# Fewer idle transposes between the first turns of W and x, and W's third chunk turned ahead of batch 1's x

## The chip, the cores and the metric

The kernel runs on one core of one Trainium2 chip. The metric is the device time of that core in microseconds (us), from one execution of the whole program; three executions are known for the kernel before. The engines are TensorE (PE; its weight loads are listed apart, as PEld), VectorE (DVE), ScalarE (ACT), GpSimd (POOL) and SyncE (SP), whose queue here issues nearly all transfers from DRAM.

## The reference: what is computed

Two conditional linear layers with residuals, over x of 8 batches x 256 rows x 1024 columns, all float32:

```python
# layer 0, per batch b: W is [1024, 1024], mask[b] is [1024, 1024] of int32
output = einsum('bsi,oi->bso', x, W) + bias
diff   = einsum('bsi,bio->bso', x, 2 * mask - 1)
h      = x + output + diff * coeff[b]
# layer 1: one of 8 weights [1024, 1024] is picked for each batch
out    = h + einsum('bsi,boi->bso', h, weight[ids[b]])
```

For a batch the first layer is thus one product of x with a matrix M[b] = W^T + I + coeff[b] * (2 * mask[b] - 1), plus a bias, and the second one product of h with w^T + I. The kernel builds these matrices and splits each float32 factor into a rounded part (hi) and a rest (lo), so that a product costs three matmuls: hi*hi, hi*lo and lo*hi.

## The kernel before

**Tiles and stages.** M[b] is handled in 8 chunks of 128 rows of the contraction index. For a chunk: SP loads the mask chunk (512 KB); ACT turns it into signs (`sign`, L609); DVE makes mask * coeff + WT (`add_sum`, L795); ACT rounds that to M_hi (`round_M`, L624); DVE subtracts to get M_lo (`rest_M`, L803); PE runs the products of the chunk (`first(n)`, L469; `rest(k)` for the second half of a chunk of batch 1). WT, the transposed W with 1 added on the diagonal, is needed by every sum. It is made once, in the opening: SP loads W in 8 column chunks (`load_W`), POOL adds the identity on the diagonal block (L387), PE transposes the chunk block by block (`turn_W(k)`, L443), the diagonal block last since it waits for POOL (`W_diag_added`), and ACT copies the turned chunk to SBUF (`copy_WT(k)`, L604). x of a batch comes in two halves; for the first batches PE transposes each (`turn_x(b, half)`, L464), ACT rounds the result (`round_x`, L649) and DVE makes the rest (`rest_x`, L820).

**Order.** Everything is written out by hand, one program per engine, each in its own fixed order, tied by semaphores. No scheduler reorders anything. In the opening, batches 0 and 1 go side by side: the running number n of a chunk stands for (batch, chunk) in the order (0,0), (0,1), (1,0), (0,2), (1,1), (0,3), (1,2), (0,4) and so on for 16 chunks. So `first(0)` and `first(1)` need batch 0's x alone, and `first(2)` is the first that needs batch 1's x. On PE the turns of W and x stand between the `first` calls. On ACT the order in the part that matters here is copy_WT(0), round_x(0,0), round_M(0), copy_WT(1), sign(1), sign(2), round_M(1), round_x(1,0), round_M(2), copy_WT(2), sign(3), sign(4), sign(5), round_M(3), round_M(4), copy_WT(3). SP issues mask chunk n, from n = 6 on, once M of chunk n - 6 is done, since six mask buffers are used in turn (`load_mask`, L247).

**Places in PSUM.** `turn_W` writes turn_ps; `turn_x(0,0)` and `turn_x(1,0)` write second_ps, and need only the earlier x to be taken out; a later turn into turn_ps waits until the one before it there was taken out (`turn_ps_free`).

**Idle transposes.** `keep_busy(count)` (L426) issues `count` transposes of the identity into first_ps that nobody reads. 20 stand ahead of turn_W(0), and more between the first turns. They wait for nothing but their place in PE's order.

Of the kernel before, what the change touches and what calls it, by code (L numbers as in the profile page):

```python
# [35 lines left out]
def build(nc, x, coeff, ids, mask, W, bias, weight, out):  # L36
# [18 lines left out]
    with ExitStack() as ctx:  # L55
# [75 lines left out]
        def chunk_of(n):  # L131
            return OPENING[n] if n < OPEN else (n // K, n % K)
# [27 lines left out]
        def M_hi_place(b, k):  # L160
            return M_place(b, k, M_hi, h_hi, w_hi_right)

        def M_lo_place(b, k):
            return M_place(b, k, M_lo, h_lo, w_lo_right)
# [35 lines left out]
        def x_arrives(b, half):  # L200
            return natural[:, :ST, half * HALF:(half + 1) * HALF] if b == 1 else x_nat[:, half, :, :]
# [11 lines left out]
        def half_count(b, half):  # L213
            return 2 * half + b if b < 2 else 2 * b + half

        def turned_x(b, half):
            banks = second_ps[:, :, :] if b < 2 and half == 0 else turn_ps[:, :, :]
            return banks.rearrange("p n (k s) -> p (n k) s", s=S)

        def turned_W(k):  # L220
            return turn_ps[:, :, :].rearrange("p n c -> p (n c)")
# [200 lines left out]
        def _(pe):  # L422
            def keep_busy(count):

                for _ in range(count):
                    nc.tensor.transpose(first_ps[:, 0, :P], ident[:, :], ident[:, :])  # L426

            def turn_ps_free(turn):
                place = TURNS.index(turn)
                if place:  # L430
                    kind, number = TURNS[place - 1][0], TURNS[place - 1][1:]
                    if kind == "x":
                        pe.wait_ge(x_done, half_count(int(number[0]), int(number[1])) + 1)
                    else:
                        pe.wait_ge(WT_done, int(number) + 1)

            def turn_W(k):
                pe.wait_ge(W_loaded[k], DMA)
                turn_ps_free(f"W{k}")
                for t in [t for t in range(K) if t != k] + [k]:  # L440
                    if t == k:
                        pe.wait_ge(W_diag_added, k + 1)
                    done = nc.tensor.transpose(turned_W(k)[:, t * P:(t + 1) * P],  # L443
                                               W_nat[:, k, t * P:(t + 1) * P], ident[:, :])
                done.then_inc(W_turned, 1)

            def turn_x(b, half):
                if b == 1:
                    pe.wait_ge(x_staged[half], DMA)
                else:  # L450
                    pe.wait_ge(x_loaded[half], DMA * max(b, 1))
                n = half_count(b, half)
                if b < 2 and half:
                    turn_ps_free(f"x{b}{half}")
                elif n == 1:
                    pe.wait_ge(x_done, 1)
                elif n == 4:

                    pe.wait_ge(h_done, 2 * K)
                elif b == 2:  # L460
                    pe.wait_ge(x_done, n)
                for k in range(K // 2):
                    for s in range(ST):
                        done = nc.tensor.transpose(turned_x(b, half)[:, k, s * P:(s + 1) * P],  # L464
                                                   x_arrives(b, half)[:, s, k * P:(k + 1) * P], ident[:, :])
                done.then_inc(x_turned, 1)
# [5 lines left out]
            def products_high_first(n):  # L472
                b, k = chunk_of(n)
                hi, lo = x_part(x_hi, h_hi, b), x_part(x_lo, h_lo, b)
                (_, M_h), (_, M_l) = M_hi_place(b, k)[0], M_lo_place(b, k)[0]
                pe.wait_ge(M_hi_done, n + 1)
                if k == 0:
                    pe.wait_ge(x_hi_done, half_count(b, 0) + 1)
                for u in range(M_h.shape[1]):
                    product(b, k, u, 0, M_h[:, u, :], hi[:, k, :], 0, 2)  # L480
                pe.wait_ge(M_done, n + 1)
                for u in range(M_h.shape[1]):
                    product(b, k, u, 1, M_l[:, u, :], hi[:, k, :], 0, 2)
                if k == 0:
                    pe.wait_ge(x_done, half_count(b, 0) + 1)
                for u in range(M_h.shape[1]):
                    done = product(b, k, u, 2, M_h[:, u, :], lo[:, k, :], 0, 2)
                return done

            def products(b, k, parts_hi, parts_lo):  # L490
                hi, lo = x_part(x_hi, h_hi, b), x_part(x_lo, h_lo, b)
                (u0, M_h), (_, M_l) = parts_hi, parts_lo
                order = range(M_h.shape[1])
                if b == 2 and k == 0:

                    order = [4, 5, 6, 7, 0, 1, 2, 3]
                for v in order:
                    u = u0 + v
                    if b >= 2 and k == 0 and u % 2 == 0:

                        if b > 2:
                            pe.wait_ge(h_done, K * (b - 1) + u + 2)
                        elif u < 4:
                            pe.wait_ge(out_taken, 3 + u // 2)
                    for j, (left, right) in enumerate(((M_h[:, v, :], lo[:, k, :]), (M_h[:, v, :], hi[:, k, :]),
                                                       (M_l[:, v, :], hi[:, k, :]))):
                        done = product(b, k, u, j, left, right, 0, 2)
                return done

            def first(n):  # L510
                b, k = chunk_of(n)
                if n in HIGH_FIRST:
                    products_high_first(n).then_inc(first_done, 1)
                    return
                if k % 4 == 0:
                    pe.wait_ge(x_done, half_count(b, k // 4) + 1)
                pe.wait_ge(M_done, n + 1)
                products(b, k, M_hi_place(b, k)[0], M_lo_place(b, k)[0]).then_inc(first_done, 1)
# [25 lines left out]
            pe.wait_ge(ident_steps, 2)  # L544
            keep_busy(20)
            turn_W(0)
            keep_busy(11)
            turn_x(0, 0)
            keep_busy(6)
            turn_W(1)  # L550
            keep_busy(2)
            first(0)
            turn_x(1, 0)
            turn_W(2)
            first(1)
            first(2)
            turn_W(3)
# [230 lines left out]
        def _(dve):  # L788
# [9 lines left out]
            def rest_M(n):  # L798
                b, k = chunk_of(n)
                dve.wait_ge(M_hi_done, n + 1)  # L800
                whole = by_quadrant(mask_place(n)[0].bitcast(F32))
                for (u0, part), (_, rounded) in zip(M_lo_place(b, k), M_hi_place(b, k)):
                    done = nc.vector.tensor_tensor(  # L803
                        part.rearrange("p u (a j) -> p a u j", j=SQ), whole[:, :, u0:u0 + part.shape[1], :],
                        rounded.rearrange("p u (a j) -> p a u j", j=SQ).bitcast(F32), ALU.subtract)
                done.then_inc(M_done, 1)
# [148 lines left out]
```

## Time and profile before

| what | value |
|---|---|
| median of 3 executions | 392.59 us (391.84 to 393.45) |
| profiled execution, its own time | 391.91 us |
| its span, first to last instruction | 390.1 us |
| PE busy | 380.9 us, 98% of the span, 2455 matmuls |
| DVE busy | 346.9 us, 89% |
| ACT busy | 258.2 us, 66% |
| POOL busy | 84.9 us, 22% |
| chain that ended last | PE 84%, DVE 6%, DMA 4%, ACT 2% |
| bytes moved | 88.59 MB, mean 227 GB/s |

The profile is one execution. Busy shares are of the span of 390.1 us; 1.8 us of the execution's own time lie outside the span. The chain that ended last is followed back from the last instruction to what released it, and so on. In a timeline row the first number is the start in us from the span's start, the second how long the row's instructions ran in all, and what stands in brackets is the idle time of that engine ahead of the row and what ended it. Matmuls overlap in the pipeline, so that a row's length is a little more than the distance from its start to the next start.

### The profile page before, as it was taken

To read this page: it belongs to the slowest core of one execution; us is meant where nothing else is said; L and a number is where in the kernel's file an instruction comes from. 1 tells how busy PE (TensorE), PEld (TensorE's weight loads), DVE (VectorE), ACT (ScalarE), POOL (GpSimd) and SP (SyncE) were. 2 spreads that over 40 slices of the span, in tenths; PEclk is the share of its full clock that TensorE was granted. 3 is DMA by queue.
4 is the path that set the end of the run, shared out by engine and by line. 5 is a ranking of instruction groups with operands and counts; after the bars stand their busy time and mean duration, and the time that the engine had idled before them with its cause. 6 is when DMAs were issued, how large, how long until landed. Compare 5 with 4: busy or idle time off the path is not lost.

```text
span 390.1 us, 7300 instructions
## 1 busy us (share of the span) xinstructions
PE 380.9 (98%) x2455; PEld 347.8 (89%) x2455; DVE 346.9 (89%) x339; ACT 258.2 (66%) x321; POOL 84.9 (22%) x95
## 2 busy tenths in 40 slices
PE   8999999999999999999999999999999999999996
PEld 8989899888899999999999999999999999999885
DVE  0889999889999999999999999999999999998930
ACT  3998797655676765686576767667665785755521
POOL 1111253642022130403004030312004030131000
PEclk9999999999999999999999999999999999999999
DMA  7999976788978999798998889788978789545411
GB/s 246 373 347 303 269 244 182 223 246 243 285 176 233 246 267 251 200 243 238 255 232 218 259 246 250 200 238 249 256 195 255 227 237 254 156 136 164 136 54 54
DMA packets 104408, 88.59 MB, mean 227 GB/s; under 512 B 49586, under 2 KB 90546, under 8 KB 104370
## 3 DMA queue, kind: packets, MB, share of 16 engines
q1 hardware_dynamic: 99618, 79.21, 75.1%
q10 hardware_dynamic: 4752, 8.92, 6.4%
q8 instruction: 19, 0.31, 0.3%
q14 instruction: 19, 0.16, 0.1%
HBM read 79.70 MB, written 8.39 MB: 226 GB/s over the span
## 4 chain that ended last, share of the span: by engine, by line
PE 84%; DVE 6%; DMA 4%; ACT 2%; issue 1%; POOL 1%; SPq 0%; ACTq 0%; POOLq 0%
PE second_ps L540 39%; PE first_ps L469 36%; PE turn_ps L469 3%; PE first_ps L540 3%; DMA natural<-in_mask_Bx4096x_ik_dram 3%; DMA masks<-in_mask_Bx4096x_ik_dram 2%; PE first_ps L426 1%; PE second_ps L469 1%; DVE M_lo L803 1%; DVE masks L795 1%; DVE h_lo L803 1%; DVE natural L795 1%; POOL w_lo_left L180 1%; DVE natural L811 1%; DVE h_lo L820 1%
## 5 line engine op out<-in xcount | busy, mean ns | idle before, releaser
L469 PE MATMUL first_ps<-x_lo,M_hi 128*128 128x256 f32 x416 | 115.5, 283 | 0.8 <-DVE M_lo L803 0.8
L469 PE MATMUL first_ps<-x_hi,M_hi 128*128 128x256 f32 x416 | 115.6, 283 | 0.3 <-ACT M_hi L624 0.3
L469 PE MATMUL first_ps<-x_hi,M_lo 128*128 128x256 f32 x416 | 115.6, 283 | 0.2 <-DVE M_lo L803 0.2
L624 ACT CAST M_hi<-masks 128x1024 fp32r<-128x1024 f32 (+1 forms) x57 | 57.5, 1010 | 67.2 <-DVE masks L795 54.8
L795 DVE SCALAR_TENSOR_TENSOR masks<-masks,coeffs,WT 128x1024 f32<-128x1024 f32 x60 | 77.6, 1295 | 15.3 <-ACT WT L604 9.1
L372 POOL TENSOR_TENSOR natural<-natural,ident 32x128 f32<-32x128 f32 x62 | 37.4, 603 | 200.1 <-DVE masks L795 159.0
L469 PEld LDWEIGHTS first_ps<-x_lo,M_hi 128*128 128x128 f32 x416 | 78.7, 192 | 2.0 <-DVE M_lo L803 1.0
L469 PEld LDWEIGHTS first_ps<-x_hi,M_hi 128*128 128x128 f32 x416 | 78.7, 192 | 1.5 <-ACT M_hi L624 0.5
L469 PEld LDWEIGHTS first_ps<-x_hi,M_lo 128*128 128x128 f32 x416 | 78.7, 192 | 0.5 <-DVE M_lo L803 0.4
L811 DVE STREAM_TRANSPOSE natural<-natural 128x1024 f32<-128x1024 f32 x62 | 76.3, 1235 | 1.2 <-POOL natural L372 1.0
L803 DVE TENSOR_TENSOR M_lo<-masks,M_hi 128x1024 fp32r<-128x1024 f32 (+1 forms) x57 | 68.3, 1198 | 2.6 <-ACT M_hi L624 2.6
L609 ACT ACTIVATE masks<-masks 128x1024 f32<-128x1024 int32 x60 | 62.7, 1055 | 5.7 <-DMA masks<-in_mask_Bx4096x_ik_dram 5.2
L540 PE MATMUL second_ps<-w_hi_right,h_lo 128*128 128x512 f32 x112 | 43.7, 390 | 0.0
L540 PE MATMUL second_ps<-w_hi_left,h_lo 128*128 128x512 f32 x112 | 43.7, 390 | 0.0
L540 PE MATMUL second_ps<-w_hi_left,h_hi 128*128 128x512 f32 x112 | 43.7, 390 | 0.0
L540 PE MATMUL second_ps<-w_hi_right,h_hi 128*128 128x512 f32 x112 | 43.7, 390 | 0.0
L540 PE MATMUL second_ps<-w_lo_left,h_hi 128*128 128x512 f32 x112 | 43.6, 389 | 0.0
L540 PE MATMUL second_ps<-w_lo_right,h_hi 128*128 128x512 f32 x112 | 43.6, 389 | 0.0
L639 ACT CAST w_hi_right<-natural 128x1024 fp32r<-128x1024 f32 x32 | 33.4, 1052 | 10.5 <-PE turn_ps L469 4.2
L639 ACT CAST w_hi_left<-natural 128x1024 fp32r<-128x1024 f32 x30 | 31.5, 1050 | 12.8 <-DVE natural L811 11.6
L180 DVE TENSOR_TENSOR w_lo_right<-natural,w_hi_right 128x1024 fp32r<-128x1024 f32 x24 | 32.3, 1344 | 2.7 <-ACT w_hi_right L639 2.7
L180 DVE TENSOR_TENSOR w_lo_left<-natural,w_hi_left 128x1024 fp32r<-128x1024 f32 x23 | 29.2, 1269 | 0.3 <-ACT w_hi_left L639 0.2
(97 smaller groups left out, 570.6 us busy)
## 6 DMA issues: line engine op xcount, KB each, us to landing
natural<-in_L_cond_weight_dram SPq DMA_DIRECT2D x248, 128.0 KB, 3.4
masks<-in_mask_Bx4096x_ik_dram SPq DMA_DIRECT2D x59, 512.0 KB, 5.0
out_dram<-out_sb ACTq DMA_DIRECT2D x32, 256.0 KB, 3.4
x_nat<-in_x_dram SPq DMA_DIRECT2D x160, 32.0 KB, 3.1
W_nat<-in_L_cond_W_dram SPq DMA_DIRECT2D x8, 512.0 KB, 8.4
x_nat<-in_x_dram SPq DMA_DIRECT2D x4, 512.0 KB, 5.7
natural<-in_mask_Bx4096x_ik_dram SPq DMA_DIRECT2D x4, 512.0 KB, 9.6
natural<-in_x_dram SPq DMA_DIRECT2D x2, 512.0 KB, 7.7
```

What stands on the lines that cost most here:

```text
L180: return engine.tensor_tensor(w_part(w_lo, g), turned_unit(g), w_part(w_hi, g).bitcast(F32), ALU.subtract)
L372: nc.gpsimd.tensor_tensor(diag, diag, ones, ALU.add).then_inc(w_diag_added, 1)
L426: nc.tensor.transpose(first_ps[:, 0, :P], ident[:, :], ident[:, :])
L469: return nc.tensor.matmul(acc(b, u), left, right, start=(k == 0 and u % 2 == 0 and j == begins), stop=(k == K - 1 and u % 2 == 1 and j == ...
L540: done = nc.tensor.matmul(out_ps(b, t), left, right, start=(u == 0 and j == 0), stop=(u == K - 1 and j == 2))
L609: nc.scalar.activation(tile.bitcast(F32), tile, ACT.Copy, scale=2.0, bias=-1.0).then_inc(sign_done, 1)
L624: done = nc.scalar.copy(part.rearrange("p u (a j) -> p a u j", j=SQ), whole[:, :, u0:u0 + part.shape[1], :])
L639: nc.scalar.copy(w_part(w_hi, g), turned_unit(g)).then_inc(w_hi_done, 1)
L795: nc.vector.scalar_tensor_tensor(out=tile, in0=tile, scalar=coeffs[:, b:b + 1], in1=WT[:, k, :], op0=ALU.mult, op1=ALU.add).then_inc(sum_d ...
L803: done = nc.vector.tensor_tensor(part.rearrange("p u (a j) -> p a u j", j=SQ), whole[:, :, u0:u0 + part.shape[1], :], rounded.rearrange("p ...
L811: nc.vector.transpose(tile, tile).then_inc(w_turned, 1)
L820: nc.vector.tensor_tensor(x_half(x_lo, h_lo, b, half), source, x_half(x_hi, h_hi, b, half).bitcast(F32), ALU.subtract).then_inc(x_done, 1)
```

## The change

The numbers of idle transposes between the first turns become 4, 4 and 3 in place of 11, 6 and 2, and turn_W(2) goes ahead of turn_x(1,0) on PE. Nothing else is changed: same arithmetic, same buffers, same order on DVE, ACT, POOL and SP.

```diff
@@ -544,14 +544,14 @@
             pe.wait_ge(ident_steps, 2)
             keep_busy(20)
             turn_W(0)
-            keep_busy(11)
+            keep_busy(4)
             turn_x(0, 0)
-            keep_busy(6)
+            keep_busy(4)
             turn_W(1)
-            keep_busy(2)
+            keep_busy(3)
             first(0)
+            turn_W(2)
             turn_x(1, 0)
-            turn_W(2)
             first(1)
             first(2)
             turn_W(3)
```

On PE at the start of the program, with the kernel before as - and the changed one as +. L426 rows are idle transposes, L443 rows turns of W (of chunk 0, then chunk 1), the L464 row the turn of batch 0's first half of x.

```order
 L426 MATMUL first_ps<-ident 128x128 x20
 L443 MATMUL turn_ps<-ident,W_nat 128x128 x8
-L426 MATMUL first_ps<-ident 128x128 x11
+L426 MATMUL first_ps<-ident 128x128 x4
 L464 MATMUL second_ps<-ident,x_nat 128x128 x8
-L426 MATMUL first_ps<-ident 128x128 x6
+L426 MATMUL first_ps<-ident 128x128 x4
 L443 MATMUL turn_ps<-ident,W_nat 128x128 x8
-L426 MATMUL first_ps<-ident 128x128 x2
+L426 MATMUL first_ps<-ident 128x128 x3
```

Nothing moved past anything here; eight idle transposes in all are gone, seven of them ahead of x's turn.

Also on PE, right behind that: the three L469 rows on top are first(0), the L443 row turns W's chunk 2, the L464 row turns batch 1's first half of x (which arrives in the buffer `natural`), and the rows below begin first(1), whose M lies in h_hi and h_lo.

```order
 L469 MATMUL first_ps<-x_hi,M_hi 128x256 x8
 L469 MATMUL first_ps<-x_hi,M_lo 128x256 x8
 L469 MATMUL first_ps<-x_lo,M_hi 128x256 x8
+L443 MATMUL turn_ps<-ident,W_nat 128x128 x8
 L464 MATMUL second_ps<-ident,natural 128x128 x8
-L443 MATMUL turn_ps<-ident,W_nat 128x128 x8
 L469 MATMUL first_ps<-x_hi,h_hi 128x256 x8
 L469 MATMUL first_ps<-x_hi,h_lo 128x256 x8
```

The turn of W's chunk 2, with its two waits (for the load, and for POOL's diagonal), now stands ahead of batch 1's x; first(1) is behind both, as it was.

On ACT the order is the same in both kernels. Around these two turns it is: M_hi of chunk 1 (into h_hi), the rounding of batch 1's x out of second_ps, M_hi of chunk 2 in two halves, and then the copy of W's chunk 2.

```order
L624 CAST h_hi<-masks 128x4x8x32
L649 CAST h_hi<-second_ps 128x1024
L624 CAST M_hi<-masks 128x4x4x32
L624 CAST w_hi_right<-masks 128x4x4x32
L604 COPY WT<-turn_ps 128x1024
```

Nothing moved: ACT takes x's turn out first and W's behind it, whichever PE made first.

## Rows read from the trace of the kernel before

**Rows 1.** The page's busy tenths of the DMA engines, 40 slices of the span.
```profile
DMA  7999976788978999798998889788978789545411
```

**Rows 2.** PE's waits from 50 us on: total us, times, longest.
```profile
PE first_ps L469 <- DVE M_lo L803: 0.8, 1, 0.8
```

**Rows 3.** The chain that ended last, 0 to 120 us: start us, us, what.
```profile
27.97 10.52 DMA natural<-in_mask_Bx4096x_ik_dram
...
39.60 1.28 DVE natural L795
...
49.35 1.67 PE turn_ps L469 x12
```

**Rows 4.** Two stretches: busy us by engine, PEclk, DMA share, GB/s.
```profile
12.00:20.00 8.00, 7.77 (x64) 7.57 (x64) 7.54 (x9) 7.29 (x9) 1.07 (x1) 1.00 1.08 364
...
30.00:42.00 12.00, 11.58 (x96) 11.28 (x96) 11.05 (x13) 10.32 (x14) 1.06 (x2) 1.00 1.13 302
```

**Rows 5.** PE's timeline: start us, us, engine, line, op, tiles, count, idle before.
```profile
1.59 4.53 PE L426 MATMUL first_ps<-ident 128*128 128x128 f32 x20 [1.59 <-POOL ident L381]
...
7.71 1.36 PE L426 MATMUL first_ps<-ident 128*128 128x128 f32 x11
8.91 1.04 PE L464 MATMUL second_ps<-ident,x_nat 128*128 128x128 f32 x8
...
12.00 1.21 PE L469 MATMUL first_ps<-x_hi,M_hi 128*128 128x256 f32 x8 [0.30 <-ACT M_hi L624]
...
15.45 1.04 PE L464 MATMUL second_ps<-ident,natural 128*128 128x128 f32 x8
16.33 1.04 PE L443 MATMUL turn_ps<-ident,W_nat 128*128 128x128 f32 x8
...
22.68 1.09 PE L443 MATMUL turn_ps<-ident,W_nat 128*128 128x128 f32 x8 [0.71 <-DMA W_nat<-in_L_cond_W_dram]
...
30.04 1.06 PE L464 MATMUL turn_ps<-ident,x_nat 128*128 128x128 f32 x8 [0.97 <-ACT WT L604]
...
42.17 1.06 PE L443 MATMUL turn_ps<-ident,W_nat 128*128 128x128 f32 x8 [0.55 <-DVE h_lo L820]
...
49.35 0.36 PE L469 MATMUL turn_ps<-h_lo,w_hi_right 128*128 128x256 f32 x1 [0.71 <-ACT WT L604]
```

**Rows 6.** ACT's timeline, columns as in rows 5.
```profile
9.99 1.01 ACT L649 CAST x_hi<-second_ps 128x1024 fp32r<-128x1024 f32 x1 [1.06 <-PE second_ps L464]
...
16.53 1.01 ACT L649 CAST h_hi<-second_ps 128x1024 fp32r<-128x1024 f32 x1 [0.31 <-PE second_ps L464]
...
22.23 1.04 ACT L624 CAST M_hi<-masks 128x1024 fp32r<-128x1024 f32 x1
...
27.95 1.03 ACT L624 CAST h_hi<-natural 128x1024 fp32r<-128x1024 f32 x1
...
38.51 1.06 ACT L609 ACTIVATE natural<-natural 128x1024 f32<-128x1024 int32 x1 [1.41 <-DMA natural<-in_mask_Bx4096x_ik_dram]
```

**Rows 7.** DVE's timeline, columns as in rows 5.
```profile
9.07 1.29 DVE L795 SCALAR_TENSOR_TENSOR masks<-masks,coeffs,WT 128x1024 f32<-128x1024 f32 x1 [9.07 <-ACT WT L604]
...
25.92 1.27 DVE L795 SCALAR_TENSOR_TENSOR natural<-natural,coeffs,WT 128x1024 f32<-128x1024 f32 x1
...
39.60 1.28 DVE L795 SCALAR_TENSOR_TENSOR natural<-natural,coeffs,WT 128x1024 f32<-128x1024 f32 x1 [0.89 <-ACT natural L609]
```

**Rows 8.** POOL's timeline: the diagonals of W's chunks 1 and 2.
```profile
9.93 0.74 POOL L387 TENSOR_TENSOR W_nat<-W_nat,ident 128x128 f32<-128x128 f32 x1 [3.42 <-DMA W_nat<-in_L_cond_W_dram]
15.67 1.07 POOL L387 TENSOR_TENSOR W_nat<-W_nat,ident 128x128 f32<-128x128 f32 x1 [4.99 <-DMA W_nat<-in_L_cond_W_dram]
```

**Rows 9.** SP's issues of x's first half and mask chunk 9.
```profile
1.88 0.43 SPq L254 DMA_DIRECT2D x_nat<-in_x_dram  x1
...
24.56 2.89 SPq L247 DMA_DIRECT2D masks<-in_mask_Bx4096x_ik_dram  x1
```

**Rows 10.** That first issue in the view of transfers: count, KB, us to landing.
```profile
x_nat<-in_x_dram SPq DMA_DIRECT2D x1, 512.0 KB, 6.3
```

## The prediction

> **What bounds the kernel now.** I read the page's slices first, then PE's waits, then the chain that ended last, and last the timelines of the four compute engines over the opening. PE is the busy engine, but the two halves of the run differ. From 50 us on PE waits once, 0.8 us for an M_lo [rows 2], so everything behind its matmul at 49.35 us [rows 5] is a fixed length of PE work, and the end moves with that matmul. Ahead of it PE has four waits of 0.5 to 1 us: at 22.68 for a chunk of W from DRAM, at 30.04 for the copy of W's chunk 4, at 42.17 for DVE's rest of x, at 49.35 for the last copy of W [rows 5]. The chain that ended last reaches 49.35 neither through the first matmuls nor through x, but through one transfer: mask chunk 10, issued at 27.97, landed 10.52 us later, then its sign on ACT (38.51) and its sum on DVE (39.60) [rows 3, 6, 7]. In the opening the transfers run without a pause: the DMA share is 1.08 at 364 GB/s from 12 to 20 us and 1.13 at 302 GB/s from 30 to 42 us [rows 4], and the page's slices show 9 right behind the first [rows 1]. So the opening is bound by how fast W, x and masks arrive. ACT sat 1.41 us and DVE 0.89 us idle for mask 10 [rows 6, 7]. These two waits, with PE's 0.55 at 42.17, are the slack into which anything that the change does at 8 to 20 us has to fit.
>
> **The change, part by part.** *Eleven idle transposes become four.* At first a transpose takes 4.53 / 20 = 0.227 us; by 7.71 they start (8.91 - 7.71) / 11 = 0.109 us apart [rows 5]. Seven fewer are 7 x 0.109 = 0.76 us, so the turn of x could start at 8.91 - 0.76 = 8.15. x lands at 1.88 + 6.3 = 8.2 [rows 9, 10], so take 8.23: 0.68 us earlier. Its last transpose ends at 9.27, and ACT, which sat idle 1.06 us for it [rows 6], rounds x at 9.31 in place of 9.99. Next on ACT is M_hi of chunk 0. It needs DVE's sum, which depends on W's chunk 0 alone and ends at 9.07 + 1.29 = 10.36 [rows 7], unmoved. ACT is free of x at about 10.3, so M_hi starts at 10.38 and ends, at 1.05 us, at 11.43; now it starts when x's cast is over, 0.91 behind 9.99, at 10.90. The gain shrinks to 0.52, and first(0) starts at 11.48 in place of 12.00. Its second and third parts need x_lo, which follows x by the whole 0.65. So first(0) is over at 15.45 - 0.65 = 14.80.
>
> *Six become four, two become three.* The four end at 8.23 + 8 x 0.109 + 4 x 0.109 = 9.54; W's chunk 1 lands at about 9.9 (POOL's start at 9.93 [rows 8]). So they stand beside a wait for a transfer, and cost and bring nothing. The diagonal is ready at 9.93 + 0.74 = 10.67, the turn ends at about 10.9, three idle transposes last till 11.2, inside the wait for M_hi at 11.48. Nothing as well; without that cover the added one costs 0.11.
>
> *W's chunk 2 ahead of batch 1's x.* This is the part that turns the sign. Chunk 2 lands where POOL's wait of 4.99 us ends, at 15.67, and POOL's diagonal ends at 15.67 + 1.07 = 16.74 [rows 8]. The kernel before turned x in that time (15.45 to 16.33) and reached W at 16.33, where only the last block was still to wait for [rows 5]. Now PE is free at 14.80 and stands 0.85 us for the load; it does seven blocks by 16.43, stands again to 16.79 for the diagonal, and x's turn starts at 16.90 and ends at 16.90 + 1.04 = 17.94. Queued behind the waiting transposes are x's turn and then first(1); who waits is ACT. Its rounding of batch 1's x moves from 16.53 to 17.97, 1.44 us later, and with it everything behind it on ACT: M_hi of chunk 2, and the copy of that same chunk 2 of W, which stands behind x in ACT's order. W is turned about 0.3 us earlier (16.79 + 0.27 against 16.33 + 1.04), but its copy gets later. The 0.65 us won at x's first half is all spent in PE's wait for the load, and nothing of it comes through.
>
> *Where the 1.44 us go.* ACT has no idle time up to M_hi of chunk 3, so 22.23 becomes 23.67 [rows 6]. DVE gets M_hi later by the same and its sum of chunk 5 goes from 25.92 to 27.36 [rows 7], ending at 28.63. M_hi of chunk 5, at 27.95 before [rows 6], waits for it and starts at 28.65: the slip is down to 0.70, since ACT had short waits for masks 6 and 7 in front. With 0.70 the turn of x at 30.04 goes to 30.74 [rows 5]. PE's own path to there is not later: its turn of W's chunk 3 goes from 22.68 to about 23.1, and first(3), held by M_lo of chunk 3, by 1.44, which PE's wait of 0.97 at 30.04 and the 0.70 cover (1.67). Then the three waits: ACT arrives 0.70 late at a wait of 1.41, DVE 0.70 late at one of 0.89, PE 0.70 late at one of 0.55. ACT's sign at 38.51 and DVE's sum at 39.60 stand. PE's turn at 42.17 slips by at most 0.15, and the wait of 0.71 ahead of 49.35 takes that. What comes through is 0.
>
> *Transfers.* SP's order is the same, but masks 8 and 9 wait for M of chunks 2 and 3. Mask 9's issue moves from 24.56 to 26.0. It took 2.89 us where an unhindered one takes 0.43 [rows 9]: the queue had no room until 27.45, which the later start still meets. If it did not, W's chunk 6 and mask 10 would be issued up to 1.44 later into a queue in which mask 10 has 10.52 us to land [rows 3], thus with several transfers still ahead of it. I cost this at 0; its upper end is the whole 1.44, and its lower end -0.3, an estimate from half a mask's time, should the gap let another transfer by.
>
> **Sum.** Gains: 0.65 on first(0), of which 0 arrives. Losses: 1.44 on batch 1's x, of which 0.54 to 0.74 goes by M_hi of chunk 5 and the rest in the waits for mask 10. The profiled execution took 391.91 (span 390.1 and 1.8 around it), and 391.91 + 0 = 391.91. It lies 0.7 below the median of the three, 392.59, so the same sum against the median gives 392.6, which I forecast. Spread alone covers 391.84 to 393.45.
>
> **The clock, with a rule weighed.** The trace shows 28 transposes and nothing else on PE ahead of the quicker spacing: 0.227 us apart from 1.59 on, 0.109 behind 7.71 [rows 5], a factor of 2 as between 1.2 and 2.4 GHz, while the granted clock stands at 1.00 later on [rows 4]. So idle transposes do raise TensorE's clock here, and taking eight out beside new waits of 0.85 and 0.36 us could let it fall. Against that: waits of 0.71 and 0.97 us [rows 5] were followed by the same quick spacing. The Trainium skill, "TensorE: Matmul & The Clock Gate", Part 4 (PE-mode transpose), holds that a transpose does not count as busy for the clock. By that, idle transposes do nothing and their removal is free; the trace disagrees, since nothing but transposes ran before the spacing halved. By either the sum stays at 0, but only the trace leaves room for the third rival.
>
> **The rivals.** *First, the earlier start comes through:* the end moves by 0.52 to 0.68, which gives 391.9 to 392.1. For it: the chain's first pieces are these transposes and x's first rounding. Against: chunk 2 of W cannot be turned before 15.67, and mask 10 lands at 38.5 regardless. *Second, the slip of batch 1's x comes through:* if masks land earlier than in this trace, or mask 9's late issue moves mask 10, the waits that should swallow 1.44 are not there. DVE's margin is only 0.89 - 0.70 = 0.19. Price 0.2 to 1.44, thus 392.8 to 394.0. *Third, on the slower side, the clock falls:* between 9.5 and 17 us PE now stands about 2 us in all where it stood 0.5, and behind it runs at half speed. The slow start lasted from 1.59 to about 7.9, 6.3 us; as long a stretch from 15.7 on makes PE do 3.1 us less work. PE would reach the turn at 30.04 about 2.0 late; less 0.55 and 0.71 that is 0.75 at the end, 393.4. Each further microsecond at the low clock adds 0.5, so from 8.8 us of it the end is 2 us late, 394.6, and slower than 0.5%. Against it the waits of 0.71 and 0.97 that left the spacing alone. *Fourth, the change does less than it says:* x's first half lands after 8.9 in most executions, and no removed transpose matters. The time is again 392.6.
>
> **How the numbers follow.** No shift 0.66 (the fourth rival is in it), first rival 0.08, second 0.16, third 0.10, of which 0.06 are beyond 2 us. 0.5% is 2 us, about what a measurement of this kernel can tell from no change. Faster by that: 0.04, kept for a better order of transfers that no row shows. Slower: 0.06 of the third and 0.02 of the second with a bad median, 0.08. Same: 0.88. The range: the spread of the executions on the lower side and half a microsecond of the first rival, 391.3; on the upper, most of the second rival and the first part of the third, 394.3.
>
> **What would show it.** In the changed kernel: x's first rounding at 9.3 on ACT; first(0) at about 11.5; the turn of W's chunk 2 at 15.7 with a PE wait of 0.8 to 0.9 for W_nat ahead of it; the rounding of batch 1's x near 18.0; M_hi of chunk 5 near 28.65; and then the old times, sign of chunk 10 at 38.5 and the matmul that began at 49.35 within 0.3 of it. The waits of ACT and DVE for mask 10 should shrink to about 0.7 and 0.2. Wrong would be: mask 10's landing moved by over 0.5 us, transposes 0.22 us apart behind 9 us, or a new wait behind 50 us.

## The result, and the profile after

The changed kernel takes 392.73 us (median of 12 executions, 392.37 to 393.40) and the kernel before 392.10 us (median of 12, 391.53 to 393.45). The ratio is 1.0019, with a 95% interval of 1.0010 to 1.0027: a loss of 0.4 to 1.1 us, inside the half per cent that was forecast as no change, but clear of zero. (A ratio here is not exactly the quotient of the two medians, which would be 1.0016; the same holds for the experiments below.) The profiled execution took 392.82 us, with a span of 391.0 in place of 390.1.

Five of PE's waits in the changed kernel; the columns are total us, times, longest:

```profile
PE turn_ps L469 <- ACT WT L604: 1.1, 1, 1.1
PE first_ps L469 <- DVE M_lo L803: 1.1, 2, 0.8
PE turn_ps L443 <- DMA W_nat<-in_L_cond_W_dram: 1.0, 2, 0.8
PE second_ps L469 <- DVE w_lo_right L803: 0.8, 1, 0.8
...
PE turn_ps L443 <- POOL W_nat L387: 0.5, 1, 0.5
```

PE's timeline of the changed kernel over the opening, with the rows that answer to those of [rows 5]:

```profile
7.41 0.60 PE L426 MATMUL first_ps<-ident 128*128 128x128 f32 x4
8.15 1.09 PE L464 MATMUL second_ps<-ident,x_nat 128*128 128x128 f32 x8
...
15.71 0.98 PE L443 MATMUL turn_ps<-ident,W_nat 128*128 128x128 f32 x7 [0.79 <-DMA W_nat<-in_L_cond_W_dram]
17.22 0.33 PE L443 MATMUL turn_ps<-ident,W_nat 128*128 128x128 f32 x1 [0.53 <-POOL W_nat L387]
17.39 1.04 PE L464 MATMUL second_ps<-ident,natural 128*128 128x128 f32 x8
...
31.06 1.06 PE L464 MATMUL turn_ps<-ident,x_nat 128*128 128x128 f32 x8
...
42.73 1.04 PE L443 MATMUL turn_ps<-ident,W_nat 128*128 128x128 f32 x8
...
50.17 0.36 PE L469 MATMUL turn_ps<-h_lo,w_hi_right 128*128 128x256 f32 x1 [1.14 <-ACT WT L604]
```

The turn of W's chunk 2 stands 0.79 us for the load and 0.53 more for POOL's diagonal, where the kernel before stood for neither. The two waits that were slack, 0.97 at 30.04 and 0.55 at 42.17 [rows 5], are gone, as PE is now late by itself there: the turns at those places begin at 31.06 and 42.73, 1.02 and 0.56 late. New waits stand earlier, 0.79 us at 22.08 for M_lo of chunk 2 and 0.65 at 25.26 for M_hi of chunk 3. The matmul that began at 49.35 begins at 50.17, 0.82 late, and the span is 0.9 longer.

ACT's and DVE's timelines of the changed kernel, at the places of [rows 6, 7], then POOL's diagonals of W's chunks 2 and 7 and of the first weight unit:

```profile
9.28 1.01 ACT L649 CAST x_hi<-second_ps 128x1024 fp32r<-128x1024 f32 x1 [0.66 <-PE second_ps L464]
...
18.46 1.01 ACT L649 CAST h_hi<-second_ps 128x1024 fp32r<-128x1024 f32 x1 [2.95 <-PE second_ps L464]
...
28.96 1.04 ACT L624 CAST h_hi<-natural 128x1024 fp32r<-128x1024 f32 x1
...
38.63 1.06 ACT L609 ACTIVATE natural<-natural 128x1024 f32<-128x1024 int32 x1 [0.27 <-DMA natural<-in_mask_Bx4096x_ik_dram]
...
45.41 1.06 ACT L609 ACTIVATE natural<-natural 128x1024 f32<-128x1024 int32 x1 [0.59 <-DMA natural<-in_mask_Bx4096x_ik_dram]
...
40.01 1.27 DVE L795 SCALAR_TENSOR_TENSOR natural<-natural,coeffs,WT 128x1024 f32<-128x1024 f32 x1
...
43.47 0.68 DVE L803 TENSOR_TENSOR M_lo<-natural,M_hi 128x512 fp32r<-128x512 f32 x1
44.07 0.68 DVE L803 TENSOR_TENSOR w_lo_right<-natural,w_hi_right 128x512 fp32r<-128x512 f32 x1
45.62 1.25 DVE L811 STREAM_TRANSPOSE x_nat<-x_nat 128x1024 f32<-128x1024 f32 x1 [0.88 <-POOL x_nat L372]
...
15.73 1.44 POOL L387 TENSOR_TENSOR W_nat<-W_nat,ident 128x128 f32<-128x128 f32 x1 [5.33 <-DMA W_nat<-in_L_cond_W_dram]
...
43.01 2.06 POOL L387 TENSOR_TENSOR W_nat<-W_nat,ident 128x128 f32<-128x128 f32 x1 [6.41 <-DMA W_nat<-in_L_cond_W_dram]
45.15 0.44 POOL L372 TENSOR_TENSOR x_nat<-x_nat,ident 32x128 f32<-32x128 f32 x1
```

Mask 10 is there at nearly the same time as before: the sign starts at 38.63 against 38.51 [rows 6]. But DVE's sum of chunk 10 starts at 40.01 with no idle time ahead of it, against 39.60 behind 0.89 us of it [rows 7]. DVE has become late by itself. Then POOL's diagonal of W's chunk 7 takes 2.06 us, and DVE waits 0.88 us for the diagonal that POOL does next. ACT's M_hi of chunk 11 waits for DVE's next sum, and the last copy of W stands behind it on ACT; that copy is what PE waits 1.14 us for at 50.17.

A second thing is late in this execution. The sign of chunk 11, whose mask comes from DRAM, starts at 45.41. In the kernel before it started at 44.84:

```profile
44.84 1.06 ACT L609 ACTIVATE natural<-natural 128x1024 f32<-128x1024 int32 x1 [0.55 <-DMA natural<-in_mask_Bx4096x_ik_dram]
```

From there to rest(0), the matmul at 49.35, it was 4.51 us, and the distance is 4.51 to 4.57 us in ten of the fourteen profiles of this document. In the changed kernel it is 50.17 - 45.41 = 4.76. So of the 0.82 us, 0.57 stand at mask 11 and 0.25 are added by DVE and POOL behind it.

### The profile page after: what moved, and what is told of

It reads as the page before. It is cut to its first block, busy times and chain, and to the rows that moved or that the text cites. A ratio compares the mean times of both kernels' runs of the same rounds, so it can differ in the third digit from the quotient of the medians.

```text
span 391.0 us, 7284 instructions
## 1 busy us (share of the span) xinstructions
PE 380.6 (97%) x2447; PEld 346.5 (89%) x2447; DVE 346.2 (89%) x339; ACT 258.3 (66%) x321; POOL 86.3 (22%) x95
## 4 chain that ended last, share of the span: by engine, by line
PE 82%; DMA 4%; DVE 3%; issue 3%; ACT 3%; POOL 2%; SPq 2%; ACTq 0%; POOLq 0%
PE second_ps L540 39%; PE first_ps L469 36%; DMA W_nat<-in_L_cond_W_dram 4%; PE turn_ps L469 3%; PE first_ps L540 3%; PE second_ps L469 1%; POOL W_nat L387 1%; DVE M_lo L803 1%; POOL w_lo_left L180 1%; DVE natural L811 1%; DVE masks L795 1%; SPq L287 1%; ACT WT L604 0%; ACT natural L609 0%; SPq L247 0%
## 5 line engine op out<-in xcount | busy, mean ns | idle before, releaser
L469 PE MATMUL first_ps<-x_lo,M_hi 128*128 128x256 f32 x416 | 115.5, 283 | 0.8 <-DVE M_lo L803 0.8
L469 PE MATMUL first_ps<-x_hi,M_hi 128*128 128x256 f32 x416 | 115.6, 283 | 0.6 <-ACT M_hi L624 0.6
L469 PE MATMUL first_ps<-x_hi,M_lo 128*128 128x256 f32 x416 | 115.6, 283 | 0.3 <-DVE M_lo L803 0.2
L469 PEld LDWEIGHTS first_ps<-x_lo,M_hi 128*128 128x128 f32 x416 | 78.7, 192 | 2.0 <-DVE M_lo L803 1.1
L469 PEld LDWEIGHTS first_ps<-x_hi,M_hi 128*128 128x128 f32 x416 | 78.7, 192 | 2.0 <-ACT M_hi L624 1.1
L469 PEld LDWEIGHTS first_ps<-x_hi,M_lo 128*128 128x128 f32 x416 | 78.7, 192 | 0.7 <-DVE M_lo L803 0.7
L803 DVE TENSOR_TENSOR M_lo<-masks,M_hi 128x1024 fp32r<-128x1024 f32 (+1 forms) x57 | 68.6, 1203 | 2.3 <-ACT M_hi L624 2.2
```

Of the source, the lines that this page charges most:

```text
L469: return nc.tensor.matmul(acc(b, u), left, right, start=(k == 0 and u % 2 == 0 and j == begins), stop=(k == K - 1 and u % 2 == 1 and j == ...
L803: done = nc.vector.tensor_tensor(part.rearrange("p u (a j) -> p a u j", j=SQ), whole[:, :, u0:u0 + part.shape[1], :], rounded.rearrange("p ...
```

## The experiments

Each kernel is compared with the kernel before in executions of the same chip. In what follows rest(0) stands for its first matmul, the one that began at 49.35 in the kernel before, and theory A is that the reordering of the two turns costs the time, by making batch 1's x late.

**The two halves of the change.**

```diff
# e1_move_only: keep_busy 11, 6, 2 as before
             first(0)
+            turn_W(2)
             turn_x(1, 0)
-            turn_W(2)
# e2_fillers_only: keep_busy 4, 4, 3, turns in the order of before
-            keep_busy(11)
+            keep_busy(4)
```

> Only the order on PE is changed (turn of W's chunk 2 ahead of batch 1's x); idle transposes stay 11, 6, 2. Theory A (the loss comes from the reordering: batch 1's x is rounded about 1.9 us late, the opening's order of work shifts, and the last copy of W comes 0.8 us late): +0.4 to +1.0 us against the kernel before, the rounding of batch 1's x near 18.4 us, the first matmul of rest(0) near 50.1. Theory B (the loss comes from the removed idle transposes): within 0.2 us of the kernel before.

> Only the idle transposes are changed (4, 4, 3); turns stay in the order of the kernel before. Theory A: batch 0's x 0.7 us early and nothing late, so 0 against the kernel before, -0.3 at best, since W, masks and x arrive no earlier. Theory B: +0.4 to +1.0 us.

e1 took 392.60 us, ratio 1.0013 (0.9998 to 1.0029); e2 took 392.15, ratio 0.9997 (0.9985 to 1.0010). The times lean as theory A says without deciding it. The timelines differ as it says: in e1 batch 1's x is rounded at 18.51 and rest(0) begins at 50.22, with the same DVE wait of 0.88 us; in e2 x is rounded at 15.86 and rest(0) begins at 49.44. Rows of e1 (PE, then POOL) and of e2 (DVE):

```profile
8.24 1.05 PE L464 MATMUL second_ps<-ident,x_nat 128*128 128x128 f32 x8
...
50.22 0.35 PE L469 MATMUL turn_ps<-h_lo,w_hi_right 128*128 128x256 f32 x1 [1.14 <-ACT WT L604]
...
42.41 2.69 POOL L387 TENSOR_TENSOR W_nat<-W_nat,ident 128x128 f32<-128x128 f32 x1 [5.78 <-DMA W_nat<-in_L_cond_W_dram]
```

```profile
39.70 1.28 DVE L795 SCALAR_TENSOR_TENSOR natural<-natural,coeffs,WT 128x1024 f32<-128x1024 f32 x1 [1.08 <-ACT natural L609]
```

The first row of e1 also shows that eleven idle transposes need not delay batch 0's x. In this execution the quick spacing came earlier, so the turn began at 8.24. That is no later than where it begins when PE waits for x itself, 8.06 to 8.37 in six profiles with four idle transposes or none. With eleven it began at 8.17 to 8.46 in five profiles, but at 8.78 in e7 and 8.91 in the kernel before. The 0.68 us that the prediction took as won are thus the upper end of what differs from execution to execution.

**POOL's diagonal.** Is DVE's wait for POOL the cause of the 0.8 us?

```diff
# e3_after_unit_first (on the changed kernel), e4_before_unit_first (on the kernel before)
             for k in range(K):
+                if k == K - 1:
+                    add_diagonal(0)
                 pool.wait_ge(W_loaded[k], DMA)
```

> The changed kernel, with POOL adding the diagonal of the second layer's first weight unit ahead of the diagonal of W's chunk 7. Theory C (of the 0.8 us at the last copy of W, DVE's wait of 0.88 us for POOL at 44.7 is the cause: POOL's diagonal of W's chunk 7 took 2.06 us beside DVE): the wait is gone, and the time falls to the kernel before, ratio 0.998 to 1.0005. Rival D (DVE and the transfers are late anyway, mask 11 landing at 45.4 in place of 44.8): it stays at +0.3 to +0.8 us.

> The kernel before, with the same change on POOL as the last one. There DVE did not wait for POOL at 44.8 in the profile. Theory C: 0 to -0.3 us against the kernel before, as the median may hold executions in which POOL was late. Rival D: 0, or +0.3 where PE's turn of W's chunk 7 waits for the diagonal now (it lies at 46.2 us, the diagonal ended at 43.5).

e3 took 392.77 us, ratio 1.0011 (0.9998 to 1.0023), e4 392.94, ratio 1.0009 (0.9996 to 1.0022). Theory C (the expectation of e3 has it, with its rival D) falls as the sole cause. In e3 DVE no longer waits for POOL, and its sum of chunk 11 then waits for mask 11, which landed at 45.8 (44.8 before), so that rest(0) begins at 50.29 all the same. DVE's timeline of e3:

```profile
44.84 1.23 DVE L813 STREAM_TRANSPOSE x_nat<-x_nat 128x1024 f32<-128x1024 f32 x1
46.87 1.28 DVE L797 SCALAR_TENSOR_TENSOR natural<-natural,coeffs,WT 128x1024 f32<-128x1024 f32 x1 [0.80 <-ACT natural L611]
```

In e1 mask 11 landed at 44.75 and only POOL was late; in e3 it was the other way round. Two conditions stand at the same place, and either makes 50.2 or so of it. Counted from the sign of chunk 11, e3 has the usual 4.51 us to rest(0), and e1 has 5.45: there 0.94 us come from DVE's wait for POOL. Why mask 11 landed between 44.4 and 45.9 in executions with the same order of transfers isn't settled; the reordering doesn't decide it, since the latest landing of all, in e6, is without it. It lay at 44.8, 44.9 and 45.1 in the kernel before, e2 and e4, at 45.9 in e6 below, and at 45.4, 44.8 and 45.8 in the changed kernel, e1 and e3.

**How late may batch 1's x be?** e5 leaves out POOL's diagonal of chunk 2 and the waits for it. e7 and e8 make x late in the kernel before, by idle transposes into second_ps.

```diff
# e5_no_diag2 (on the changed kernel; the shortened waits are not shown)
-                nc.gpsimd.tensor_tensor(diag, diag, ident[:, :], ALU.add).then_inc(W_diag_added, 1)
+                if k != 2:
+                    nc.gpsimd.tensor_tensor(diag, diag, ident[:, :], ALU.add).then_inc(W_diag_added, 1)
# e7_x_late_8, e8_x_late_16 (on the kernel before): 8 and 16
             first(0)
+            for _ in range(16):
+                nc.tensor.transpose(second_ps[:, 0, :P], ident[:, :], ident[:, :])
             turn_x(1, 0)
```

> The changed kernel, with the diagonal of W's chunk 2 left out (POOL adds nothing there, the last block isn't held; the output lacks that 1 on 128 columns). PE's wait of 0.53 us at 17.2 goes and batch 1's x is rounded at 17.9 in place of 18.46. Theory A2 (the slip of batch 1's x comes through where it exceeds DVE's slack for mask 10): about half of the loss goes, +0.0 to +0.4 us against the kernel before, DVE's sum of chunk 10 at 39.7 with a short idle time ahead of it. Rival E (the loss is decided at 42 to 46 us by the transfers and POOL, whatever happens at 18 us): +0.5 to +0.9 as in the changed kernel.

> The kernel before, with 8 more idle transposes ahead of batch 1's x: x, W's chunk 2 and first(1) are late by 0.87 us. Theory A2: inside the slack of about 0.9 to 1.1 us that DVE has for mask 10, so within 0.2 us of the kernel before. Rival E: also about 0, as nothing else is changed.

> The same with 16 more: 1.74 us late. Theory A2: DVE's slack is used up, DVE's sum of chunk 10 starts at 39.9 to 40.2 with no idle time ahead, +0.3 to +0.8 us. Rival E: 0 to 0.2.

e5 took 392.47 us, ratio 1.0011 (0.9997 to 1.0025); e7 392.72, ratio 1.0007 (0.9995 to 1.0018); e8 392.88, ratio 1.0012 (0.9999 to 1.0025). None of the times is clear of zero. The timelines place the edge. First DVE's sum of chunk 10 in e5, then in e8, then PE's late wait in e8:

```profile
39.40 1.28 DVE L796 SCALAR_TENSOR_TENSOR natural<-natural,coeffs,WT 128x1024 f32<-128x1024 f32 x1 [0.30 <-ACT natural L610]
```

```profile
39.37 1.28 DVE L797 SCALAR_TENSOR_TENSOR natural<-natural,coeffs,WT 128x1024 f32<-128x1024 f32 x1 [0.23 <-ACT natural L611]
...
99.50 0.39 PE L469 MATMUL first_ps<-x_lo,M_hi 128*128 128x256 f32 x1 [1.39 <-DVE M_lo L805]
```

With batch 1's x rounded at 15.86 (e2) or 17.27 (e7) DVE is idle 1.08 us at this place, with 17.79 (e5) 0.30, with 17.83 (e8) 0.23, and with 18.46 (the changed kernel) not at all. Mask 10 also moves, its sign starting between 38.27 and 38.83 in these five, so it is better to take the time at which DVE is free (start less idle time): 38.62, 38.84, 39.10, 39.14 and 40.01. Where DVE waits for the sign, its sum starts 1.09 us behind the sign's start. In the changed kernel the mask alone would thus allow 38.63 + 1.09 = 39.72, and DVE comes 0.29 us later than that. So the slack ends somewhere between 17.83 and 18.46, and the changed kernel lies past it. In e5, with 0.67 us of the slip removed, rest(0) began at 49.15; but both masks were early there too (signs at 38.31 and 44.43), so how much of that is the slip's doing isn't shown. For e8 the expectation missed: first(0) ran earlier than in the kernel before (11.55 against 12.00), x was 1.30 and not 1.74 us late, the slack wasn't used up, rest(0) began at 49.11, and yet the span was 391.1. Something behind 50 us took a microsecond, which leads to the second point.

**More than one gate.** The end is tied to the matmul at 98 to 100 us, behind PE's last wait for an M_lo. It lies 390.1 - 98.48 = 291.6 ahead of the end of the span in the kernel before, and 391.0 - 99.44 = 291.6 in the changed one, 391.1 - 99.50 = 291.6 in e8 and 389.7 - 98.07 = 291.6 in e10 below. Rest(0) isn't tied so firmly to it: the distance from rest(0) to that matmul is 49.1 us in the kernel before and 49.3 in the changed one, but 49.8 in e4 and e7, where PE waited 0.4 us at 61.8, and 50.4 in e8. That second wait, of e7, and the wait at the same place in e10:

```profile
61.84 0.38 PE L469 MATMUL first_ps<-x_lo,h_hi 128*128 128x256 f32 x1 [0.40 <-DVE h_lo L805]
```

```profile
60.45 0.39 PE L469 MATMUL first_ps<-x_lo,h_hi 128*128 128x256 f32 x1 [0.63 <-DVE h_lo L803]
```

In e7 the chain that ended last runs to it from a weight unit in flight till 51.90, through POOL's diagonal, DVE's transpose and the sums of chunks 12 and 13.

**Another order of transfers.** If the opening is bound by what arrives, the order of arrival should move the end more than the order on PE.

```diff
# e10_unit_behind_mask (on the kernel before)
             load_mask(10)
-            load_unit(0)
             load_W(7)
             load_mask(11)
+            load_unit(0)
# and on DVE
-            turn_w(0)
             add_sum(11)
+            turn_w(0)
```

> The kernel before, with SP issuing W's chunk 7 and mask 11 ahead of the second layer's first weight unit, and DVE making the sum of chunk 11 ahead of that unit's transpose. If the transfers set the end of the opening, masks 10 and 11 and W's chunk 7 land 1 to 1.4 us earlier and the first matmul of rest(0) starts at 48.3 to 48.7 in place of 49.35: -0.5 to -1.0 us. If DVE's or PE's own work sets it by then, 0 to -0.3. If the late weight unit holds the second layer, it is slower.

e10 took 391.62 us, ratio 0.9980 (0.9968 to 0.9991), faster than both kernels. Mask 10 lands at 37.25 in place of 38.5, mask 11 at 41.7 in place of 44.8, and rest(0) begins at 47.73, 1.6 us earlier. But PE's last wait ends at 98.07 in place of 98.48, so in this profile 1.2 us are given back in between, 0.63 of them as PE's wait at the second gate (the row above). The edit also moves one transpose on DVE, and the two parts were not run apart. The start of rest(0) in e10:

```profile
47.73 0.36 PE L469 MATMUL turn_ps<-h_lo,w_hi_right 128*128 128x256 f32 x1 [0.29 <-ACT WT L604]
```

**The reordering with that slack removed.** This is the sharpest test of theory A. e12 puts the changed kernel on e10's order of transfers; e14 is e12 with the two turns put back.

```diff
# from e12_after_unit_behind to e14_fillers_unit_behind
             first(0)
-            turn_W(2)
             turn_x(1, 0)
+            turn_W(2)
```

> The changed kernel, with W's chunk 7 and mask 11 ahead of the second layer's first weight unit, as in e10. Masks 10 and 11 land earlier, so the wait that swallows part of the slip of batch 1's x is shorter. Theory A2: the slip now costs more, +0.5 to +1.2 us against e10 (391.6), so 392.1 to 392.8. Rival G (the end is now set by the second gate at 60 us, where the weight units' landing decides): within 0.3 us of e10.

> e12 without its reordering of the two turns: idle transposes 4, 4 and 3, turns in the order of the kernel before, and W's chunk 7 and mask 11 ahead of the first weight unit. Theory A2 (only the reordering costs; transfers' order gains): as e10, ratio 0.997 to 0.999 to the kernel before, the first matmul of rest(0) near 47.9. If e10's gain was chance, or e12's loss came from the idle transposes: 1.000 to 1.002.

e12 took 393.11 us, ratio 1.0023 (1.0011 to 1.0035); e14 took 391.75, ratio 0.9976 (0.9963 to 0.9989). They ran on different chips, each beside the kernel before. The two ratios are 0.0047 apart, 1.8 us, and their intervals are far from each other. The idle transposes 4, 4, 3 are in both. In e12 mask 10 lands at 37.3 and DVE's sum of it starts only at 40.19, without idle time; in e14 it starts at 38.95. DVE's timeline of e12 and of e14, each with PE's rest(0):

```profile
40.19 1.48 DVE L795 SCALAR_TENSOR_TENSOR natural<-natural,coeffs,WT 128x1024 f32<-128x1024 f32 x1
...
49.48 0.36 PE L469 MATMUL turn_ps<-h_lo,w_hi_right 128*128 128x256 f32 x1
```

```profile
38.95 1.27 DVE L795 SCALAR_TENSOR_TENSOR natural<-natural,coeffs,WT 128x1024 f32<-128x1024 f32 x1
...
48.28 0.36 PE L469 MATMUL turn_ps<-h_lo,w_hi_right 128*128 128x256 f32 x1 [0.29 <-ACT WT L604]
```

In neither does mask 11 set the pace: it landed at 42.2 and 41.9, and its sign started at 44.96 and 43.77 without a wait for it. Batch 1's x is rounded at 18.67 in e12 and at 15.87 in e14, 2.80 us apart. ACT's waits for earlier masks, 1.62 us in e14 and none in e12, take most of that. Once the masks no longer set DVE's pace, what is left of the slip comes through by 40.19 - 38.95 = 1.24 us at DVE and 1.20 us at rest(0), and 1.7 us in the spans of the profiled executions (391.8 against 390.1). The expectation of e12 had 0.5 to 1.2 us over e10, so it was too low. Rival G, of the expectation of e12, falls.

**A try at the second gate.**

```diff
# e13_unit3_behind_sums (on e10), DVE
-            turn_w(3)
             add_sum(12)
             add_sum(13)
             rest_M(12)
             add_sum(14)
             rest_M(13)
+            turn_w(3)
```

> e10 with DVE's transpose of weight unit 3 moved behind the sums and rests of chunks 12 and 13. If the matmul at 60.45 in e10 waits because this transpose waits for a weight unit that lands late, PE's wait of 0.63 there goes and the time is 0.3 to 0.7 us below e10. If the masks 12 and 13 land no earlier than the sums ran, nothing changes.

e13 took 393.27 us, ratio 1.0022 (1.0005 to 1.0039): e10's gain is lost. The wait of 0.6 us on h_lo stays, and a new one is behind it:

```profile
PE second_ps L469 <- DVE w_lo_right L803: 1.5, 1, 1.5
...
PE first_ps L469 <- DVE h_lo L803: 0.6, 1, 0.6
```

The transpose delayed M of the next chunk instead, since the rounding of unit 3 stands ahead of it on ACT.

**The clock.**

```diff
# e6_no_fillers (on the kernel before)
-            keep_busy(11)
-            keep_busy(6)
-            keep_busy(2)
```

> The kernel before without the 11, 6 and 2 idle transposes between the first turns; the 20 at the start stay. Theory of the third rival (PE's clock falls when it stands idle there): transposes or matmuls behind 9 us at twice the spacing (0.22 us for 128 columns), and up to 1 us slower. Rival: the spacing stays at 0.11 us, batch 0's x is turned when it lands, at 8.2 us, and the time is within 0.2 us of the kernel before, as with 4, 4 and 3.

e6 took 393.20 us, ratio 1.0016 (0.9996 to 1.0037), unclear. The spacing did not fall back, and the granted clock stayed at 1.00, in spite of waits at 8.11, 9.85, 16.39 and 22.09. PE's timeline of e6:

```profile
8.11 1.09 PE L464 MATMUL second_ps<-ident,x_nat 128*128 128x128 f32 x8 [0.47 <-DMA x_nat<-in_x_dram]
9.85 1.09 PE L443 MATMUL turn_ps<-ident,W_nat 128*128 128x128 f32 x8 [0.65 <-DMA W_nat<-in_L_cond_W_dram]
...
16.39 1.13 PE L443 MATMUL turn_ps<-ident,W_nat 128*128 128x128 f32 x8 [0.64 <-DMA W_nat<-in_L_cond_W_dram]
```

Eight transposes take 1.09 us here; at the slow spacing they took 1.91 us from 5.97 on in the kernel before. What lengthened this execution was mask 11, whose sign started at 45.93, a late transfer as told above. Whether leaving the idle transposes out has a part in that isn't shown.

## Why the prediction was right or wrong

*The forecast of no change beyond half a per cent held:* 392.6 was forecast, 392.73 measured. That the two lie so close is luck. The forecast was a shift of 0 on a median of three, 392.59, and the kernel before has a median of 392.10 in twelve executions. The kernel did get slower, by 0.4 to 1.1 us, so "what comes through is 0" failed.

*The reading of the chain:* the prediction says that the chain that ended last reaches 49.35 "neither through the first matmuls nor through x". The chain of the kernel before does pass x, twice, ahead of the pieces in [rows 3]:

```profile
9.99 1.01 ACT x_hi L649
...
17.82 1.13 DVE h_lo L820
```

The second of these is the rest of batch 1's x, and from it the chain goes through M_lo of chunk 2 to the issue of a mask at 20.16 and the landing of that mask. So the very x that the change delays was on the chain.

*Where the turn of W's chunk 2 stands:* right. PE stood 0.79 us for the load (0.85 forecast) and 0.53 for the diagonal (0.36). The rounding of batch 0's x started at 9.28 (9.31 forecast).

*The gain of 0.68 us at batch 0's x:* against the profile of before it came (8.15, 8.23 forecast), but it rested on one execution. The step that failed is the reading of 8.91 as a property of the kernel. The first 20 transposes took 4.53 us in the profile of before and 3.85 in that of e2, and with eleven idle transposes the turn of x begins anywhere from 8.17 (e4) to 8.91 (8.24 in e1), against 8.15 in the changed kernel and 8.11 in e6. In five of seven profiles with eleven, removing them could bring 0.4 us at most. The fourth rival, as a mechanism, describes those better than the sum did, though x landed at 8.2 and not after 8.9.

*The size of the slip:* 1.44 us forecast, 18.46 - 16.53 = 1.93 measured. Of the difference, 1.44 - 1.07 = 0.37 us is POOL's diagonal, taken at its length in one execution. In the runs the same instruction took between 0.54 and 1.56 us at this place. The time at which this x is rounded without the change also varies (16.53 in the profile of before, 15.85 in e4, whose program on PE is the same), which makes the slip 2.6 us against such an execution.

*How much the waits swallow:* this is the step that turned 0 into a loss. M_hi of chunk 5 was forecast to be 0.70 late and was 28.96 - 27.95 = 1.01 late. DVE's margin for mask 10 was put at 0.89 - 0.70 = 0.19; it was over-drawn, and the sum of chunk 10 came 0.41 late, 0.12 of it with the sign. DVE itself was free for it 40.01 - 38.71 = 1.30 us later than before, more than the 1.01, since a subtraction (L803 at 36.18) took 1.50 us beside POOL's diagonal at 36.14 where 1.22 is usual. "PE's turn at 42.17 slips by at most 0.15" failed with it: it slipped 0.56. The second rival, "the slip of batch 1's x comes through", named this margin and priced it at 0.2 to 1.44 us. The measured 0.4 to 1.1 us lies within it, and e12 against e14 shows the mechanism where no mask covers it. Its other two conditions, masks landing earlier and mask 10 moved by mask 9's late issue, did not occur in the changed kernel. It had been given 0.16, too little for a margin of 0.19 us under a term that was itself estimated at 1.44.

*What follows on POOL* was not foreseen. A DVE that was 0.4 us late met POOL's diagonal of chunk 7, which took 2.06 us against 0.84 in the kernel before, and in the same execution mask 11 was 0.57 us late as well, which no run ties to the change. e1 and e3 show either alone to be enough for 50.2. How the loss divides between them over many executions stays open; the intervals of e1 and e2 overlap, so they don't give the reordering's share in this order of transfers.

*Transfers:* mask 10 landed at 38.6 (38.5 before), as forecast, and mask 9's later issue (26.49, after 24.56) cost nothing, as it ran 0.86 us in place of 2.89 [rows 9] and the next issue left at 27.40.

*"Everything behind 49.35 is a fixed length":* wrong as a rule. It held to 0.1 us for before and after, but in e4, e7, e8 and e10 a second wait at 61 us or a longer one at 99.5 added 0.6 to 1.3 us. The fixed length begins at 98.5.

*The clock, the third rival:* it did not fall with four, four and three idle transposes, nor with none between the turns (e6; the 20 at the start stayed).

## What to carry to other kernels

In an opening bound by transfers, work that waits for a later transfer is best not put ahead of work whose data is there already: here the turn of W's chunk 2, arriving at 15.7, held back an x that had landed at 13.9, and ACT took x first anyway. A slack read from one execution (0.89 us) is no cover for a slip whose size is read from the same execution, and idle time in front of an engine should be spent by reordering what arrives (0.8 us gained in e10 and 0.9 in e14, both with one transpose moved on DVE too) rather than by shaving fillers (nothing in e2). The best kernels found, e10 and e14, have the turns as before and W's chunk 7 and mask 11 ahead of the first weight unit.

## What the runs showed of the hardware

POOL's small diagonal, 128x128, takes 0.45 us alone and up to 2.69 us beside DVE's subtractions, and these took 0.68 us undisturbed and 0.95 beside POOL. In the kernel before POOL got its turn between two of them; in the changed one and in e1 it was done only when all were, at 45.07 and 45.10. The Trainium skill, "SBUF — State Buffer", section "SBUF: two separate sides", describes VectorE and GpSimd as sharing a pair of ports that one of them holds for a whole instruction, also for VectorE's operations with two inputs from SBUF while GpSimd reads SBUF. The lengths agree with that: 2.06 us is about the rest of one subtraction (43.01 to 43.47), two of 0.6 us, and the diagonal itself; and the 2.69 us of e1 are 42.41 to 43.50, the same two, and the diagonal. Who comes next when both wait is not shown by these runs.

TensorE took up the quick spacing at different times in executions of the same first 20 transposes: they lasted 3.74 (e14), 3.81 (e13), 3.85 (e2), 3.95 (e4), 4.11 (e10), 4.38 (e12), 4.47 (e5) or 4.53 us (before, changed, e1 and four more). Differences of half a microsecond ahead of 9 us should not be read as the kernel's.
